# Two transformer layers on eight cores: negated maxima written straight into doubled column tiles by head group, a new order of the steps, and eleven places with identity products of TensorE

## The chip, the cores and the metric

The kernel runs on all 8 cores of one Trainium2 chip. The metric is the device time of the slowest core, in microseconds (us). Each core has five engines that run side by side, each through its own list of instructions: TensorE (PE, the products), VectorE (DVE), ScalarE (ACT, here the exponentials and gelus), GpSimd (POOL) and SyncE (SP, which issues the DMA transfers). They wait for each other with semaphores.

## The reference

Two layers are computed for x of 2 batches of 512 tokens of 128 numbers, with a context of 77 tokens per batch:

```
x = x + mha(ln(x), ln(x))            # layer 0: 16 heads of 8, softmax over 512 keys
x = x + mha(ln(x), ln(context))      # 77 keys
x = x + moe(ln(x))                   # 8 experts, gelu, hidden size 512, the best two weighted
x = ln1(x + mha(x, x, causal))       # layer 1, in halves of 256 tokens
x = ln2(x + mha(x, context))
out = ln3(x + moe(x))
```

`mha` is softmax(q k^T / sqrt(8)) v by head, with a product before and after it. The softmax subtracts each row's maximum before the exponential; any shift of a row that is the same for all of its keys gives the same result.

## The kernel before, in words

A core computes layer 0 for one batch, 512 tokens in four tiles of 128, and layer 1 for the 128 tokens that it owns. Attentions are numbered a = 0 (self, layer 0), 1 (cross, layer 0), 2 (self, layer 1) and 3 (cross, layer 1). In layer 0 an attention has two query halves h of two tiles and two pairs gp of head groups (a head group is four heads); each (a, h, gp) is an item, `ITEMS`.

What every engine does is a walk through one table written by hand, `ORDER` (L92 to L126), read into `PLAN`. A step, such as `max 0 0 1`, has a part on PE, one on DVE and sometimes one on ACT, POOL or SP; each engine does its own part of the steps in the order of the table. Most steps write their product to one of three PSUM banks (`ps_ring`), which pass from step to step in the order of the table (`RING`): PE waits until the evacuation of the step three places back has signalled `done`, and the evacuating engine waits for `written`.

An item of attention goes as follows. `max` steps: PE multiplies q and k (L635 for a = 0, 128x512; L644 and L645 with the causal mask for a = 2; L649 for cross attention), and DVE reduces the bank to maxima in `m_raw` (L936, L941). For a = 0 an item has 16 of them, two tiles x two head groups x four heads. `mcols` (L942): once all maxima of the item are there, DVE writes their negation into the one tile `m_cols`, as a rounded part (L957) and the remainder (L958); for a = 2 the maxima of two key halves are first joined (L953). `mt` (L651): PE turns that tile, and DVE adds it to a spare row of q (L967), so that the score product subtracts the maximum. `unit` (L666): PE forms the scores again (L697, or L680 and L681 for a = 2), and ACT takes their exponential (L520). The first unit of an item waits for `mt`. `av` (L727) multiplies with v, `oev`, `otr`, `aturn` and `oproj` normalise, turn and project the result, and DVE adds it to x (L990). Norms go `norma`, `normb`, `normc`, `turn`.

The table begins with 26 maxima for the first item and the second, ahead of the first unit; between the later units stand single maxima. In layer 1 the own token tile waits for the end of the last expert of layer 0 (`turn x1 1`), and from there on a single chain runs through the self attention, the cross attention (its two items one after the other), and the last experts. Those are `fc1` (L801 in layer 1, with gelu on ACT, L530), `fc2` (L812) and `rgate`, the gates, which take an exponential on ACT (L544) and another of its function tables.

## Time and profile before

| | before |
|---|---|
| median of 3 runs | 264.2 us (264.12 to 265.61) |
| profiled execution | 265.4 us, span 263.3 us (core 3; the eight cores 257.9 to 263.3) |
| PE busy | 221.4 us, 84%, 1691 products |
| DVE busy | 160.6 us, 61%, 520 instructions |
| ACT busy | 137.1 us, 52%, 249 instructions |
| POOL busy | 37.7 us, 14%, 63 instructions |
| granted TensorE clock, mean of core 3 | 0.890 of full speed |

The table is of one profiled execution on its slowest core. Busy shares are means over stages with different limits: the granted clock, the waits and the busy time of a single stretch are read from the views by stretch and in order of time.

### The profile page before, as it was taken

The page shows a single profiled execution, that of the slowest core. Times are in us where ns is not written, and L with a number is a line of the kernel's source. Part 1 is how long each engine was busy: PE and PEld are TensorE (multiplying, and loading weights), DVE is VectorE, ACT ScalarE, POOL GpSimd, SP SyncE. Part 2 cuts the span into 40 slices and gives each one's busy share as a digit, 9 for nine tenths or more (in the row PEclk, how much of TensorE's full clock was granted, in tenths as well). Part 3 has the DMA queues.
Part 4 walks back from the last instruction along what each step waited for, and adds up shares of the span by engine and source line. Part 5 has one row for each costly group of instructions (what it writes and reads, how often), then busy time and mean ns, then how long its engine had stood idle before and what let it go on. Part 6 is the DMA issues. An engine that isn't in the chain of part 4 may idle for free. (4 is left out here: it accounts for less than half of the span.)

```text
span 263.3 us, 4677 instructions; the slowest of 8 cores (257.9 to 263.3 us)
## 1 busy us (share of the span) xinstructions
PE 221.4 (84%) x1691; PEld 178.0 (68%) x1691; DVE 160.6 (61%) x520; ACT 137.1 (52%) x249; POOL 37.7 (14%) x63
## 2 busy tenths in 40 slices
PE   2996898999999978889999999999679835638891
PEld 2984346667676654559999998998667524417791
DVE  7659898998854694974551527554788143354225
ACT  8486003756678737186845858602166512306950
POOL 6046266800000310000001000000000610001000
PEclk9999556999999999897999999999799955555999
DMA  5915755400000011000300242602000000000000
GB/s 146 273 61 125 197 157 174 146 2 1 2 0 2 2 33 69 0 2 1 102 0 4 80 159 74 230 20 80 1 2 0 2 0 0 0 0 5 0 0 10
DMA packets 7390, 14.26 MB, mean 54 GB/s; under 512 B 883, under 2 KB 1736, under 8 KB 7368
## 3 DMA queue, kind: packets, MB, share of 16 engines
q1 hardware_dynamic: 7368, 13.97, 17.5%
q8 instruction: 13, 0.21, 0.3%
q14 instruction: 9, 0.07, 0.1%
HBM read 12.86 MB, written 0.07 MB: 49 GB/s over the span
## 5 line engine op out<-in xcount | busy, mean ns | idle before, releaser
L520 ACT ACTIVATE P<-ps_sc 128x1024 f32<-128x1024 f32 (+2 forms) x46 | 43.6, 986 | 36.8 <-PE ps_sc L697 36.5
L936 DVE TENSOR_REDUCE m_raw<-ps_ring 128x1 f32<-128x512 f32 (+1 forms) x96 | 52.3, 594 | 6.3 <-PE ps_ring L635 3.4
L530 ACT ACTIVATE P<-ps_sc,cols 128x256 f32<-128x256 f32 (+1 forms) x96 | 33.6, 448 | 24.0 <-PE ps_sc L799 20.6
L812 PE MATMUL ps_ring<-w,P 128*128 128x128 f32 x320 | 38.2, 275 | 0.0
L812 PEld LDWEIGHTS ps_ring<-w,P 128*128 128x128 f32 x320 | 36.9, 192 | 0.2
L635 PE MATMUL ps_ring<-k_m,q 128*128 128x512 f32 x64 | 28.6, 541 | 3.2 <-DMA k_m<-k_st 2.7
L1064 DVE SCALAR_TENSOR_TENSOR x<-ps_ring,comb,x 128x128 f32<-128x128 f32 x39 | 12.2, 347 | 28.9 <-PE ps_ring L812 27.3
L477 ACT ACTIVATE hi_part<-ps_ring,cols 128x256 fp32r<-128x256 f32 (+2 forms) x40 | 17.9, 523 | 19.5 <-PE ps_ring L595 9.8
L635 PEld LDWEIGHTS ps_ring<-k_m,q 128*128 128x128 f32 x64 | 13.4, 226 | 13.2 <-DVE m_raw L936 6.8
L727 PE MATMUL ps_o<-P,v_aug 128*32 128x256 f32 (+1 forms) x384 | 21.5, 349 | 0.2 <-ACT P L520 0.2
L697 PEld LDWEIGHTS ps_sc<-q,k_m 128*128 128x128 f32 x128 | 18.8, 196 | 3.8 <-ACT P L520 1.3
L697 PE MATMUL ps_sc<-q,k_m 128*128 128x256 f32 x128 | 21.4, 297 | 0.0
L797 PE MATMUL ps_sc<-mT_hi,w_hi 128*128 128x256 f32 x64 | 19.9, 310 | 0.0
L798 PE MATMUL ps_sc<-mT_lo,w_hi 128*128 128x256 f32 x64 | 18.7, 292 | 0.0
L799 PE MATMUL ps_sc<-mT_hi,w_lo 128*128 128x256 f32 x64 | 18.6, 291 | 0.0
L441 POOL TENSOR_SCALAR kc_m<-kc,cols 128x312 fp32r<-128x312 f32 x8 | 8.4, 1066 | 56.6 <-DVE kc L893 56.6
L727 PEld LDWEIGHTS ps_o<-P,v_aug 128*32 128x32 f32 x384 | 9.9, 109 | 7.5 <-issue 2.5
L644 PE MATMUL ps_ring<-mask_r,ident_r 128*128 128x256 f32 x32 | 11.2, 367 | 3.1 <-DVE k_m L893 2.4
L893 DVE SCALAR_TENSOR_TENSOR q<-ps_ring,cols,hi_part 128x256 fp32r<-128x256 f32 (+1 forms) x18 | 7.3, 449 | 10.4 <-ACT hi_part L477 10.0
L798 PEld LDWEIGHTS ps_sc<-mT_lo,w_hi 128*128 128x128 f32 x64 | 12.8, 200 | 0.1
L797 PEld LDWEIGHTS ps_sc<-mT_hi,w_hi 128*128 128x128 f32 x64 | 12.7, 199 | 0.1
L799 PEld LDWEIGHTS ps_sc<-mT_hi,w_lo 128*128 128x128 f32 x64 | 12.8, 199 | 0.0
(149 smaller groups left out, 361.8 us busy)
## 6 DMA issues: line engine op xcount, KB each, us to landing
w<-in_w SPq DMA_DIRECT2D x24, 256.0 KB, 3.6
watt<-in_watt SPq DMA_DIRECT2D x4, 512.0 KB, 5.4
w_raw<-in_w SPq DMA_DIRECT2D x8, 256.0 KB, 3.7
k_m<-k_st SPq DMA_DIRECT2D x8, 128.0 KB, 2.6
rows<-in_rows SPq DMA_DIRECT2D x1, 896.0 KB, 10.0
watt<-in_watt SPq DMA_DIRECT2D x4, 128.0 KB, 5.2
w_raw<-in_mask SPq DMA_DIRECT2D x2, 256.0 KB, 9.4
x<-in_x SPq DMA_DIRECT2D x1, 256.0 KB, 2.8
```

What stands on the lines that cost most here:

```text
L477: ins = act.activation(hi_part[i % HI_PARTS][:, c:c + w], bank[:, c:c + w], ACT.Identity, bias=col(bias + low[0]), scale=col(low[1]))
L520: act.activation(P[t % PRING][0:p, :, 0:w], ps_sc[t % 2][0:p, :, 0:w], ACT.Exp, scale=float(HD) ** -0.5, **hidden_keys).then_inc(wide_done, 1)
L530: ins = act.activation(dst, src, ACT.Gelu, bias=col(COL_B1 + (L * E + e) * NC + c))
L635: pe.matmul(bank[:, :], q[a][:, 2 * gp + g, q0 + t * 128:q0 + (t + 1) * 128], k_m[:, 2 * gp + g, j, :], start=True, stop=True).then_inc(ba ...
L697: ins = pe.matmul(sc[0:p, jj, i * nq:(i + 1) * nq], keys, q[a][:, g, qs], start=True, stop=True)
L727: ins = pe.matmul(ps_o[R * j:R * (j + 1), 0:nq], vals, pr, start=g == 0 and kb == 0, stop=g == 1 and kb == last)
L797: pe.matmul(dst, w_hi[e][:, m], mT_hi[:, n], start=True, stop=False)
L798: pe.matmul(dst, w_hi[e][:, m], mT_lo[:, n], start=False, stop=False)
L799: ins = pe.matmul(dst, w_lo[e][:, m], mT_hi[:, n], start=False, stop=True)
L812: ins = pe.matmul(bank[:, i * 128:(i + 1) * 128], hidden(P[t % PRING], L, c)[:, i * 128:(i + 1) * 128], w, start=c == 0, stop=c == NC - 1)
L936: dve.tensor_reduce(m_raw[i % 2][:, t, g, j:j + 1], bank[:, 0:S if a == 0 else S // HALVES], AX.X, ALU.max).then_inc(bank_done, 1)
L1064: ins = dve.scalar_tensor_tensor(x[:, t, :], bank[:, i * 128:(i + 1) * 128], comb[:, t, e:e + 1], onto[:, t, :], ALU.mult, ALU.add)
```

## The change

The maxima are reduced with a negation straight into the tile that is turned, `m_cols`, of which there are now two, by turns; the remainder L958 is dropped, so that only the rounded negated maximum is subtracted (the scores of a row are shifted by it alike). For a = 0 the maxima are ordered by head group, and `mt` has two parts, one for each head group: the first unit waits for the first part, the fifth for the second. `mcols` is left for a = 2 alone, as one minimum of two halves (`m_half`). A new step `fill` has four products of the identity with itself into a ring bank on PE, which PE itself marks as done; it stands at eleven places of the table, 14 times in all: after the first norm's turn and normb of the context, at the end of the first self attention, in the first cross attention, and ten in layer 1, six of them around `ln1`. `mT_hi` and `mT_lo` take the place of the first k staging tile. The table `ORDER` is rewritten throughout: residuals of the first layer are loaded later on POOL, `wsplit` stands between the moves of k on SP, maxima of the next item stand at other places, four more maxima of a = 2 stand ahead of `turn x1 1`, both q products, all maxima and both `mt` of a = 3 stand together, and four `fc1` stand ahead of `rgate` in layer 1.

```diff
-COUNTED = ("max", "unit", "av", "fc1", "fc2", "wsplit", "wload")
+COUNTED = ("fill", "max", "mt", "unit", "av", "fc1", "fc2", "wsplit", "wload")
...
-    qproj 0 1 1; max 0 0 1 *6; max 0 0 0 *16; max 0 0 1; mcols 0 0 0; max 0 0 1; mt 0 0 0; max 0 1 0 *2; unit 0 0 0;
+    kproj 0 1 1; max 0 0 0; vproj 0; max 0 0 0 *9; mt 0 0 0; max 0 0 1; max 0 0 0; unit 0 0 0; max 0 0 1 *2;
...
+ITEMS = [s[1:4] for s in PLAN if s[0] == "av" and s[4] == 0]
+ITEM = {it: i for i, it in enumerate(ITEMS)}
...
+        mT_hi, mT_lo = k_st[0][:, 0, :], k_st[0][:, 1, :]
...
-        m_cols = sb("m_cols", [128, HT, 2, 128], f32r)
+        m_half = [sb(f"m_half{i}", [128, HALVES, 2, GH]) for i in range(2)]
+        m_cols = [sb(f"m_cols{i}", [128, HT, 2, 128], f32r) for i in range(2)]
...
                 elif s[0] == "mt":
...
-                    pe.wait_ge(mcols_ready, ORD[("mcols",) + s[1:]] + 1)
...
+                    if a == 2:
+                        pe.wait_ge(mcols_ready, ORD[("mcols",) + s[1:4]] + 1)
+                    else:
+                        wait_done(pe, ("max", a, h, gp, 2 * GH * (part + 1) - 1 if a == 0 else n_max(a) - 1))
...
-                    if u == 0:
-                        wait_done(pe, ("mt", a, h, gp))
+                    if u == 0 or (a == 0 and u == n_units(0) // 2):
+                        wait_done(pe, ("mt", a, h, gp, 0 if u == 0 else 1))
...
+                elif s[0] == "fill":
+
+                    pe.matmul(bank[:, 0:128], ident_r[:, :], ident_r[:, :], start=True, stop=True).then_inc(bank_written, 1)
+                    for i in range(1, 4):
+                        ins = pe.matmul(bank[:, i * 128:(i + 1) * 128], ident_r[:, :], ident_r[:, :],
+                                        start=True, stop=True)
+                    ins.then_inc(signals(s)[1], 1)
...
-                    if m == 0 and i >= 2:
-                        dve.wait_ge(mcols_ready, ORD[("mcols",) + ITEMS[i - 2]] + 1)
...
+                    if m == 0:
+                        dve.wait_ge(pads_ready, 1)
+                        if i >= 2:
+                            wait_written(dve, ("mt",) + ITEMS[i - 2] + (n_mt(ITEMS[i - 2][0]) - 1,))
...
+                    if a == 0:
+                        g, t, j = m // (2 * GH), m // GH % 2, m % GH
+                        dve.tensor_reduce(heads[:, t, g, j:j + 1], bank[:, :], AX.X, ALU.max,
+                                          negate=True).then_inc(bank_done, 1)
...
                 elif s[0] == "mcols":
...
-                    link(dve.tensor_scalar(hi, raw, -1.0, None, ALU.mult))
-                    dve.scalar_tensor_tensor(lo, raw, -1.0, hi.bitcast(f32), ALU.mult,
-                                             ALU.subtract).then_inc(mcols_ready, 1)
+                    i = ITEM[s[1:]]
+                    wait_done(dve, ("max",) + s[1:] + (n_max(2) - 1,))
...
+                    dve.tensor_tensor(heads, both[0], both[1], ALU.min).then_inc(mcols_ready, 1)
```

Three places show what the new table does to an engine's list. A row has the line, the operation, what is written and read, the shape, and how many such instructions follow each other.

The first place is PE at the start of the first self attention (L635 is the score product of a maximum, L658 the turn of the maxima, L697 the scores of a unit). Before:

```order
L635 MATMUL ps_ring<-k_m,q 128x512 x24
L658 MATMUL ps_ring<-ident_r,m_cols 128x128 x4
L635 MATMUL ps_ring<-k_m,q 128x512 x2
L697 MATMUL ps_sc<-q,k_m 128x256 x4
L635 MATMUL ps_ring<-k_m,q 128x512 x2
```

After the change the same three are L646, L672 and L712, and L622 is the projection of v:

```order
L646 MATMUL ps_ring<-k_m,q 128x512
L622 MATMUL ps_ring<-watt,hT 128x128 x4
L646 MATMUL ps_ring<-k_m,q 128x512 x9
L672 MATMUL ps_ring<-ident_r,m_cols 128x128 x2
L646 MATMUL ps_ring<-k_m,q 128x512 x2
L712 MATMUL ps_sc<-q,k_m 128x256 x4
```

Twelve score products instead of 26 stand ahead of the first unit, and the turn has two products instead of four.

The second place is DVE in the self attention of layer 1, from the evacuation of k on (L936 is the reduction, L893 the evacuation of k, L967 the addition of the turned maxima). Before:

```order
L936 TENSOR_REDUCE m_raw<-ps_ring 128x1 x11
L953 TENSOR_TENSOR m_raw<-m_raw 128x8
L957 TENSOR_SCALAR m_cols<-m_raw 128x8
L958 SCALAR_TENSOR_TENSOR m_cols<-m_raw,m_cols 128x8
L936 TENSOR_REDUCE m_raw<-ps_ring 128x1
L967 TENSOR_TENSOR k_m<-ps_ring,k_m 32x2x128 x4
L893 SCALAR_TENSOR_TENSOR k_m<-ps_ring,cols,hi_part 128x256 x2
L936 TENSOR_REDUCE m_raw<-ps_ring 128x1 x10
```

After, with L965, L915 and L987 for these three, L978 for the minimum of the halves and L949 for the evacuation of v:

```order
L915 SCALAR_TENSOR_TENSOR k_m<-ps_ring,cols,hi_part 128x256 x4
L965 TENSOR_REDUCE m_half<-ps_ring 128x1 x11
L978 TENSOR_TENSOR m_cols<-m_half 128x8
L965 TENSOR_REDUCE m_half<-ps_ring 128x1 x3
L987 TENSOR_TENSOR k_m<-ps_ring,k_m 32x2x128 x4
L949 TENSOR_TENSOR v_aug<-ps_ring,rows 128x4x4x8 x4
```

The second half of k is evacuated ahead of all these maxima, the second item has six maxima behind the first minimum where it had eleven, and the evacuation of v stands between them.

The third place is PE in the last cross attention (L551 turns the norm's result, L595 is the q product, L649 the score product of a maximum, L697 the scores of a unit, L727 the product with v). Before:

```order
L551 MATMUL ps_ring<-ident,xhat 128x128
L595 MATMUL ps_ring<-qcT,watt 128x128 x2
L649 MATMUL ps_ring<-kc_m,q 128x312 x2
L658 MATMUL ps_ring<-ident_r,m_cols 128x128 x2
L595 MATMUL ps_ring<-qcT,watt 128x128 x2
L697 MATMUL ps_sc<-q,kc_m 77x128 x8
L649 MATMUL ps_ring<-kc_m,q 128x312 x2
L727 MATMUL ps_o<-P,vc_aug 32x128 x8
L658 MATMUL ps_ring<-ident_r,m_cols 128x128 x2
L697 MATMUL ps_sc<-q,kc_m 77x128 x8
```

After, with L561, L605, L660, L672, L712 and L742 for the same, and L768 and L770 for a fill:

```order
L561 MATMUL ps_ring<-ident,xhat 128x128
L768 MATMUL ps_ring<-ident_r 128x128
L770 MATMUL ps_ring<-ident_r 128x128 x3
L605 MATMUL ps_ring<-qcT,watt 128x128 x4
L660 MATMUL ps_ring<-kc_m,q 128x312
L768 MATMUL ps_ring<-ident_r 128x128
L770 MATMUL ps_ring<-ident_r 128x128 x3
L660 MATMUL ps_ring<-kc_m,q 128x312 x3
L672 MATMUL ps_ring<-ident_r,m_cols 128x128 x4
L768 MATMUL ps_ring<-ident_r 128x128
L770 MATMUL ps_ring<-ident_r 128x128 x3
L712 MATMUL ps_sc<-q,kc_m 77x128 x16
```

The two items stand side by side, step by step, with three fills between them; five more fills stand ahead of the first row, behind the projection of the self attention.

## Rows read from the trace of the kernel before

**Rows 1.** Stretches: us, busy (x) of PE, PEld, DVE, ACT, POOL; clock, DMA, GB/s.
```profile
25.00:28.00 3.00, 2.43 (x6) 0.94 (x6) 2.88 (x6) 0.00 (x0) 1.44 (x2) 0.94 0.77 173
...
28.00:44.00 16.00, 13.88 (x30) 7.72 (x31) 14.45 (x25) 0.40 (x1) 9.30 (x10) 0.50 0.54 169
...
42.30:93.00 50.70, 50.70 (x465) 35.47 (x464) 38.91 (x88) 35.53 (x42) 9.94 (x10) 0.98 0.10 32
...
130.00:180.00 50.00, 49.72 (x424) 49.15 (x424) 23.75 (x87) 27.98 (x69) 1.19 (x2) 1.00 0.25 87
...
212.00:242.60 30.60, 16.42 (x90) 12.50 (x91) 13.71 (x61) 8.06 (x20) 1.81 (x4) 0.50 0.00 1
```

**Rows 2.** Order of time, first attention: start, us, operation, count, [idle before <-releaser].
```profile
22.00 0.87 DVE L927 TENSOR_TENSOR v_aug<-ps_ring,rows 128x128 f32<-128x128 f32 x4
...
24.92 0.93 PE L635 MATMUL ps_ring<-k_m,q 128*128 128x512 f32 x3 [1.66 <-DMA k_m<-k_st]
...
25.43 3.68 DVE L936 TENSOR_REDUCE m_raw<-ps_ring 128x1 f32<-128x512 f32 x6
...
39.97 0.50 DVE L957 TENSOR_SCALAR m_cols<-m_raw 128x16 fp32r<-128x16 f32 x1
...
41.59 0.69 DVE L967 TENSOR_TENSOR q<-ps_ring,q 128x512 fp32r<-128x512 f32 x1 [0.31 <-PE ps_ring L658]
...
43.60 1.03 ACT L520 ACTIVATE P<-ps_sc 128x1024 f32<-128x1024 f32 x1 [19.27 <-PE ps_sc L697]
```

**Rows 3.** Lines, 42.3 to 93 us: count, busy us, mean ns, idle before.
```profile
L936 DVE TENSOR_REDUCE m_raw<-ps_ring 128x1 f32<-128x512 f32 x40 | 25.4, 684 | 2.8 <-PE ps_ring L635 2.7
...
L957 DVE TENSOR_SCALAR m_cols<-m_raw 128x16 fp32r<-128x16 f32 x4 | 1.8, 449 | 0.1
...
L958 DVE SCALAR_TENSOR_TENSOR m_cols<-m_raw,m_cols 128x16 fp32r<-128x16 f32 x4 | 1.2, 310 | 0.1
...
L893 DVE SCALAR_TENSOR_TENSOR q<-ps_ring,cols,hi_part 128x256 fp32r<-128x256 f32 x4 | 1.8, 480 | 2.9 <-ACT hi_part L477 2.5 <-issue 0.4
...
L658 PE MATMUL ps_ring<-ident_r,m_cols 128*128 128x128 f32 x12 | 1.5, 248 | 0.0
...
L990 DVE TENSOR_TENSOR x<-ps_ring,res 128x256 f32<-128x256 f32 x1 | 0.4, 424 | 0.8 <-PE ps_ring L748 0.8
```

**Rows 4.** Order of time, PE, score products of maxima between units.
```profile
56.10 0.63 PE L635 MATMUL ps_ring<-k_m,q 128*128 128x512 f32 x2
...
58.09 0.39 PE L635 MATMUL ps_ring<-k_m,q 128*128 128x512 f32 x1
```

**Rows 5.** Order of time, first cross attention and first expert's product.
```profile
111.95 0.17 DVE L957 TENSOR_SCALAR m_cols<-m_raw 128x16 fp32r<-128x16 f32 x1
...
119.72 0.48 PE L797 MATMUL ps_sc<-mT_hi,w_hi 128*128 128x256 f32 x1
```

**Rows 6.** Order of time, DVE, self attention of layer 1.
```profile
186.68 4.55 DVE L936 TENSOR_REDUCE m_raw<-ps_ring 128x1 f32<-128x256 f32 x11
```

**Rows 7.** Order of time, PE, last cross attention.
```profile
215.26 0.45 PE L551 MATMUL ps_ring<-ident,xhat 128*128 128x128 f32 x1 [3.29 <-DVE xhat L882]
...
216.35 1.19 PE L595 MATMUL ps_ring<-qcT,watt 128*128 128x128 f32 x4 [0.64 <-ACT qcT L496]
...
221.60 1.18 PE L595 MATMUL ps_ring<-qcT,watt 128*128 128x128 f32 x4
...
222.43 1.36 PE L697 MATMUL ps_sc<-q,kc_m 128*77 128x128 f32 x8
...
229.61 1.08 PE L727 MATMUL ps_o<-P,vc_aug 77*32 77x128 f32 x16 [0.77 <-ACT P L520]
```

**Rows 8.** Order of time, PE, last experts, behind the gates.
```profile
247.85 2.16 PE L801 MATMUL ps_sc<-mT,w 128*128 128x128 f32 x16 [1.05 <-ACT P L530]
```

**Rows 9.** Lines, PE, 120 to 210 us, at full clock for the most part.
```profile
L727 PE MATMUL ps_o<-P,v_aug 128*32 128x128 f32 x128 | 4.3, 276 | 0.2 <-ACT P L520 0.2
...
L595 PE MATMUL ps_ring<-hT,watt 128*128 128x128 f32 x8 | 1.2, 275 | 0.0
```

More of the change, by code:

```diff
@@ L74, in n_units, with n_mt @@
     return {0: 8, 1: 2, 2: 4, 3: 2}[a]
+def n_mt(a):
+    return 2 if a == 0 else 1
 def n_av(a):
@@ new lines @@
+    norma sa; normb sa; normc sa; norma ctx; turn sa; fill; normb ctx; fill; normc ctx; kproj 0 0 0; maskr;
+    turn ctx; qproj 0 1 0; qproj 0 0 0; kproj 0 0 1; qproj 0 1 1; qproj 0 0 1; ckproj 0; wsplit; kproj 0 1 0;
+    kproj 0 1 1; max 0 0 0; vproj 0; max 0 0 0 *9; mt 0 0 0; max 0 0 1; max 0 0 0; unit 0 0 0; max 0 0 1 *2;
+    unit 0 0 0; max 0 0 0 *2; unit 0 0 0; max 0 0 0; unit 0 0 0; max 0 0 0; max 0 0 1; av 0 0 0; max 0 0 0;
+    max 0 0 1 *2; av 0 0 0; mt 0 0 0; resid 0 0; max 0 0 1 *2; unit 0 0 0; wsplit; max 0 0 1; unit 0 0 0;
@@ new lines @@
+    unit 0 1 0; av 0 0 1; max 0 1 1; oev 0 0 1; max 0 1 1; unit 0 1 0; otr 0 0 1; mt 0 1 0; av 0 1 0; aturn 0 0;
+    max 0 1 1; unit 0 1 0; mt 0 1 1; max 0 1 1; oproj 0 0; unit 0 1 0 *2; wsplit; norma caq 0; max 0 1 1 *2;
+    normb caq 0; max 0 1 1; av 0 1 0; resid 0 1; unit 0 1 0; normc caq 0; unit 0 1 1; max 0 1 1; resid 1 0;
+    av 0 1 0; unit 0 1 1; av 0 1 0; oev 0 1 0; max 0 1 1; turn caq 0; max 0 1 1; unit 0 1 1 *2; otr 0 1 0; mt 0 1 1;
+    qproj 1 0 1; qproj 1 0 0; unit 0 1 1 *2; av 0 1 1 *2; max 1 0 1 *2; unit 0 1 1; max 1 0 0; unit 0 1 1;
@@ new lines @@
+    max 1 0 1; av 0 1 1; max 1 0 1; max 1 0 0 *2; av 0 1 1; max 1 0 0; oev 0 1 1; cvproj 0; otr 0 1 1; fill;
+    mt 1 0 0; aturn 0 1; mt 1 0 1; oproj 0 1; unit 1 0 0 *2; fill; norma caq 1; unit 1 0 1 *2; av 1 0 0;
+    normb caq 1; oev 1 0 0; normc caq 1; turn caq 1; otr 1 0 0; qproj 1 1 0; qproj 1 1 1; av 1 0 1; max 1 1 0;
+    oev 1 0 1; max 1 1 0; resid 1 1; otr 1 0 1; max 1 1 1; max 1 1 0; aturn 1 0; max 1 1 0; max 1 1 1; qzero;
+    max 1 1 1; mt 1 1 0; oproj 1 0; max 1 1 1; unit 1 1 0; norma moe 0; turn ctx1; mt 1 1 1; unit 1 1 0;
@@ new lines @@
+    fc1 0 1; fc2 0 1; max 2 0 1; kproj 2 0 0; fc1 0 1; max 2 0 1; fc2 0 1; max 2 0 0 *2; fc1 0 1; max 2 0 0 *2;
+    fc2 0 1 *2; wload; max 2 0 1 *2; fc1 0 1; max 2 0 0; wload; fc2 0 1; max 2 0 0; fc2 0 1; gbias 0 1; max 2 0 1;
+    max 2 0 0; turn x1 1; max 2 0 1; max 2 0 0; max 2 0 1; kproj 2 0 1; kproj 2 1 1; wload; max 2 0 0 *2;
+    max 2 0 1 *3; max 2 0 0; resid 2 0; max 2 0 0 *5; fill; wload; mcols 2 0 0; max 2 0 1 *3; mt 2 0 0; vproj 2;
+    max 2 0 1; unit 2 0 0; max 2 0 1 *2; unit 2 0 0; mcols 2 0 1; unit 2 0 0; mt 2 0 1; unit 2 0 0; av 2 0 0;
@@ new lines @@
+    unit 2 0 1; cvproj 1; unit 2 0 1; av 2 0 0; oev 2 0 0; unit 2 0 1; wload; unit 2 0 1; otr 2 0 0; ckproj 1;
+    av 2 0 1 *2; fill; oev 2 0 1; otr 2 0 1; aturn 2 0; oproj 2 0; fill *2; norma ln1; normb ln1; normc ln1;
+    fill *3; turn ln1; fill; qproj 3 0 1; qproj 3 0 0; max 3 0 1; resid 3 0; fill; max 3 0 1; max 3 0 0 *2;
+    mt 3 0 1; mt 3 0 0; fill; unit 3 0 1 *2; unit 3 0 0 *2; av 3 0 1; oev 3 0 1; av 3 0 0; otr 3 0 1; oev 3 0 0;
+    otr 3 0 0; aturn 3 0; oproj 3 0; norma ln2; normb ln2; normc ln2; wload; turn ln2; route 1 0; rsoft 1 0;
@@ L960, in _ @@
+                    heads = m_cols[i % 2][:, 0, :, :].rearrange("p g (j c) -> p g j c", c=R)[:, :, :, HR]
+                    both = [m_half[i % 2][:, kh, :, :] for kh in range(HALVES)]
+                    dve.tensor_tensor(heads, both[0], both[1], ALU.min).then_inc(mcols_ready, 1)
                 elif s[0] == "mt":
-                    a, h, gp = s[1:]
+                    a, h, gp, part = s[1:]
                     nq = 128 * q_tiles(a)
-                    maxima = bank[:, 0:2 * nq].rearrange("p (g n) -> p g n", g=2)
+                    gs = slice(2 * gp + part, 2 * gp + part + 1) if a == 0 else slice(2 * gp, 2 * gp + 2)
```

95 lines of the change are left out of this document (32 added, 63 removed).

## Prediction, made before the changed kernel ran

> **What bounds the kernel now.** I read the page first, then the clock and the busy time of each engine by stretch, then the start of the first attention in order of time, then the groups of lines inside that attention, and last the four places where TensorE (PE) stands empty. The page says that PE is busy 84% of the span; the stretches say what that mean hides. From 130 to 180 us, in the first experts, PE is full (49.72 of 50.00 us) at a granted clock of 1.00, that is 2.4 GHz, and nothing that isn't work of PE matters there [rows 1]. From 42.3 to 93 us, in the first self attention, PE is recorded as full too (50.70 of 50.70), but VectorE (DVE) has 38.91 us of work in the same stretch and is close behind it [rows 1]. Between 28 and 44 us the granted clock is 0.50, which is 1.2 GHz; DVE is busy 14.45 of 16.00 us there, and ScalarE (ACT) 0.40 [rows 1]. From 212 to 242.6 us PE works 16.42 of 30.60 us, and again at 0.50 [rows 1]. So there are two places with air: the ramp into the first attention, and everything behind 182 us, where one core has only its own 128 tokens.
>
> The ramp in order of time: the first scores come at 24.92 us, the first reduction at 25.43, and then DVE does nothing but maxima (six in 3.68 us, 0.61 each) until the negated copies at 39.97. The product that turns them is added to q at 41.59, and the first exponential begins at 43.60, after ACT was idle for 19.27 us [rows 2]. Before the first unit 26 of the 64 score products of this attention are done, though the unit itself uses the maxima of one head group only, which are eight (two tiles of four heads).
>
> **The change part by part.** Everything is costed against the profiled execution, whose own time is 265.4 us (span 263.3 us); the median of the runs shown is 264.2 us. I carry differences over to the median.
>
> *First attention.* Sixteen maxima had to be there, now the 8 of one head group, and two others stand among them in the new order: ten reductions, 10 x 0.61 = 6.1 us behind 25.43. The v projection now stands behind the first score, and its four additions cost 0.87 us on DVE [rows 2]; its four products are 0.6 us of PE at full clock (eight of that size in 1.2 us [rows 9]). The addition to q has half the width: a 128x256 addition took 0.424 us against 0.69 for 128x512 [rows 2, 3]. That is 25.43 + 6.1 + 0.87 + 0.6 + 0.4 = 33.4 us for the first unit, 8.9 us before its present place (41.59 + 0.69 = 42.3). But work isn't saved by that: 12 of the 64 score products are now done by then, where 26 were, so 14 more fall into the stretch behind it. Their price there is bounded from both sides. If PE sets the pace, one more product costs 0.24 us (two in 0.63 us, one in 0.39 [rows 4]), 3.4 us in all, and 5.5 us are left. If DVE sets it, one costs 25.4 / 40 = 0.635 us [rows 3], 8.9 us in all, and nothing is left. DVE would have in this stretch its 38.91 us, less 3.0 for the negating pairs (1.8 + 1.2 [rows 3]), plus 8.9: 44.8 us of some 56 (93 - 33.4, less the gain). That is below full, so PE is the nearer bound, but in the first 20 us after the first unit the maxima stand closer than that mean, and I take off 2 us more: **-3.5 us** (0.0 to -5.5). What is removed from DVE here costs nothing by itself where PE is full; it is counted only in the load just named.
>
> *Cross attention of the first layer.* Four pairs of mcols go, 0.17 us and a second operation like it [rows 5], about 0.36 us with each pair, on a chain in which PE waits for DVE. The first expert's product at 119.72 us [rows 5] comes 4 x 0.36 = **1.4 us** earlier. The two fills in this stretch stand where PE waits for a reduction or an exponential, and are costed at nothing; without that cover each is 4 products of a kind of which 12 took 1.5 us, 0.5 us [rows 3].
>
> *First experts.* Four more maxima of the next attention are done ahead of the turn of the second half (12 where 8 were). PE is full there [rows 1], and each puts 0.24 us on it at the least [rows 4]: **+1.0 us**. The weights' transfers and wsplit's change places on SP's queue; the first of these weights is used at 119.72 us [rows 5], so I cost that at nothing. That the k moves have another transfer between them matters only if the scores of the second pair wait; 10 maxima of the first pair lie ahead of them (6.1 us).
>
> *Self attention of the second layer.* Twenty instead of 24 maxima are left after the turn, at 4.55 / 11 = 0.41 us [rows 6], 1.6 us. The negation had three operations each time, 0.17 us for one like them [rows 5] and about 0.2 with the gap behind it, and now has one: 2 x 2 x 0.2 = 0.8 us. On the other side v's additions (0.87 us for the like ones [rows 2]) stand ahead of the last three maxima, where only the smaller ones of the cross v's stood: 0.4 us, an estimate. Sum **-2.0 us**.
>
> *Cross attention of the second layer.* The two head groups went one after the other: the q products of the first at 216.35, of the second at 221.60, 5.25 us later [rows 7]. Now the second stand right behind the first, which take 1.19 us: 4.06 us earlier. In exchange the first group's eight scores (1.36 us [rows 7]) lie ahead of the second's, which now ends last: -2.7 us. One negating pair less on that chain (0.4 us) pays for the one fill that I expect not to be hidden (0.5 us at full clock, up to 1.0 at half). **-2.7 us**. The five fills behind oproj have the 3.29 us until 215.26 as cover [rows 7]; at 0.5 to 1.0 us they take 2.5 to 5.0, and are late by 1.7 at worst.
>
> *Second experts.* Four experts' gelu now stand ahead of the table change for the gates, so the wait of 1.05 us in front of 247.85 goes [rows 8]: **-1.1 us** (0 if another takes its place).
>
> Sum: -3.5 - 1.4 + 1.0 - 2.0 - 2.7 - 1.1 = -9.7. From 264.2 that gives **254.5 us** (255.7 for a profiled execution like that of before).
>
> **The rivals.** *The fills hold the clock at 2.4 GHz in the last cross attention.* The five fills put twenty products into the place where PE goes empty at 212 us and where the clock stands at 0.50 from then on [rows 1]. At full clock a q product takes half: eight in 1.2 us against four in 1.19 [rows 7, 9], 1.2 us for the eight; sixteen av products take 4.3 / 8 = 0.54 us (128 in 4.3) against 1.08 [rows 7, 9], 1.1 for both groups; scores, turns and oproj come to another 1.1 us in the same proportion. That is 3.4 us more: 251.1 us. For it speaks that the clock rose at the start of the first attention once PE had work without gaps. Against it speaks that the clock fell near 28 us although PE had been busy 2.43 of the 3.00 us before [rows 1]. The Trainium skill, "TensorE: Matmul & The Clock Gate", section "What's actually happening", says that the throttled state is the default and that activity releases it; by that rule the fills would keep the clock up and this rival would come true. The trace of before agrees with it at 44 us, where the clock rose behind the first units, and less so near 28 us.
>
> *DVE sets the pace of the first attention.* Then the 14 maxima cost 8.9 us and the first term is 0: 258.0 us. For it: DVE is second in load, and the maxima are pushed closer together at the start. Against: 44.8 us of work in 56.
>
> *No gain: the clock stays low in the first attention.* Half the clock lasts from about 28 to 44 us now [rows 1]. With single maxima between the first units PE has gaps, and if some 20 us of units run at half speed, 10 us are lost: 264.5 us, no change. Against: behind the first units PE has scores, maxima and av ready together.
>
> *Slower: the negating reduction costs a pass of its own.* If a negated maximum costs as much more as the smallest operation of DVE, 0.17 us [rows 5], then the 52 + 20 + 4 = 76 reductions on the paths named put on 12.9 us: 264.2 - 9.7 + 12.9 = 267.4 us. The change is a loss from 9.7 / 76 = 0.13 us each on. No row of before has a negated reduction. Against it: an operation with two arithmetic steps took 0.480 us at 128x256, one with a single step 0.424 [rows 3], so a step within an operation costs little. The Trainium skill, "Vector Engine (DVE) Microarchitecture Reference", section "The handlers used by existing operations", has the negation as a sign mask that is written when the reduction is set up; by that rule this rival gains nothing, and no run shown so far can confirm it.
>
> **How the numbers follow.** The forecast has 0.50, the clock rival 0.20, DVE as bound 0.18, no gain 0.08, slower 0.04. The low end is the clock rival with PE's price for the 14 maxima (251.1 - 2.0 = 249.1); the high end is DVE as bound with a third of the second layer's 5.8 us missing (258.0 + 1.9 = 259.9). So 249.0 to 260.0 us holds some 0.85 of it. A difference of 1%, 2.6 us, is about what a measurement of this kernel can tell from none: faster by more than that 0.88, within it 0.08, slower 0.04.
>
> **What would show it.** The first exponential near 35 us instead of 43.60; the last av of the first attention about 3.5 us earlier; the first expert's product near 115 us; mean time of a negated reduction as in [rows 3]; q of both groups of the last attention side by side; granted clock in the stretch behind the five fills (0.50 in my forecast, 1.00 in the rival). The prediction is wrong if DVE shows no idle time in the first attention, or if the time won at the ramp is gone by its end.

## The result and the profile after

The changed kernel takes 256.79 us (median of 4 runs, 256.42 to 257.86) where the kernel before takes 264.16 us: a ratio of 0.9718, 95% interval 0.9681 to 0.9756, so it is faster by 2.8%. The prediction said 254.5 us, 249.0 to 260.0. Where a run below is compared, its ratio to the kernel before is the number to go by, since the medians still hold single disturbed runs.

Seven moments can be found in every trace: the first exponential, the end of the last av of the first attention, the first expert's product, the turn `x1 1`, the two additions to x behind the last two projections, and the end of VectorE's last operation. Between them lie the stages of the program. The table has their lengths in us, as the median over the eight cores of a profiled execution; the predicted column is the prediction's own term.

| stage | before | after | difference | predicted |
|---|---|---|---|---|
| to the first exponential | 42.51 | 34.20 | -8.3 | -8.9 |
| from there to the last av | 48.87 | 53.53 | +4.7 | +5.4 |
| first cross attention | 26.80 | 27.71 | +0.9 | -1.4 |
| first experts, to the turn | 61.40 | 62.95 | +1.6 | +1.0 |
| self attention, layer 1 | 29.39 | 27.05 | -2.3 | -2.0 |
| cross attention, layer 1 | 22.05 | 19.73 | -2.3 | -2.7 |
| last experts and norm | 27.30 | 26.03 | -1.3 | -1.1 |
| sum | 258.3 | 251.2 | -7.1 | -9.7 |

The page's first lines say only that the span is 8.4 us shorter with PE as busy as before, 221.7 us against 221.4:

```profile
PE 221.7 (87%) x1747; PEld 182.4 (72%) x1747; DVE 157.1 (62%) x500; ACT 136.8 (54%) x249; POOL 38.3 (15%) x64
```

Six of seven stages moved as forecast, within 0.7 us each. One did not: the first cross attention became longer, and it is 2.3 of the 2.6 us by which the sum was missed.

The stretches of the changed kernel that answer to [rows 1], with the same columns (us, busy us of PE, weight loads, DVE, ACT and POOL with their counts, granted clock, DMA share, GB/s):

```profile
25.00:28.00 3.00, 2.84 (x11) 2.54 (x11) 1.02 (x3) 0.00 (x0) 2.92 (x5) 0.50 0.87 195
28.00:44.00 16.00, 15.84 (x80) 9.87 (x79) 14.75 (x28) 3.99 (x4) 10.75 (x12) 0.70 0.67 188
42.30:89.00 46.70, 46.60 (x430) 32.51 (x422) 38.82 (x89) 30.81 (x37) 7.20 (x9) 1.00 0.08 25
...
206.50:234.00 27.50, 19.41 (x117) 15.99 (x116) 11.89 (x50) 7.11 (x16) 4.39 (x7) 0.53 0.00 1
```

Between 28 and 44 us ACT now has 3.99 us of exponentials where it had 0.40, and the clock is at 0.70 in the mean, since it rises near 37 us. From 42.3 to 89 us it is at 1.00. The last cross attention is at half clock for the most part, as before (0.53). The start in order of time, DVE first, then ACT, answers to [rows 2]:

```profile
25.96 0.69 DVE L961 TENSOR_REDUCE m_cols<-ps_ring 128x1 fp32r<-128x512 f32 x1 [1.39 <-PE ps_ring L646]
27.67 0.88 DVE L949 TENSOR_TENSOR v_aug<-ps_ring,rows 128x128 f32<-128x128 f32 x4 [1.01 <-PE ps_ring L622]
28.47 5.46 DVE L961 TENSOR_REDUCE m_cols<-ps_ring 128x1 fp32r<-128x512 f32 x9
33.85 0.41 DVE L987 TENSOR_TENSOR q<-ps_ring,q 128x256 fp32r<-128x256 f32 x1
```

```profile
35.67 1.03 ACT L530 ACTIVATE P<-ps_sc 128x1024 f32<-128x1024 f32 x1 [12.07 <-PE ps_sc L712]
37.38 3.01 ACT L530 ACTIVATE P<-ps_sc 128x1024 f32<-128x1024 f32 x3 [0.68 <-PE ps_sc L712]
44.18 1.94 ACT L530 ACTIVATE P<-ps_sc 128x1024 f32<-128x1024 f32 x2 [3.79 <-PE ps_sc L712]
```

The addition to the first half of q ends at 34.26 (33.85 + 0.41), 0.9 us behind the 33.4 that was worked out, and the first exponential begins at 35.67. Then comes what the prediction took two us off for: the first head group's four units are done quickly, and ACT is idle for 3.79 us until the maxima of the second group are there. The reduction itself costs what it did, with the negation in it (columns as in [rows 3], from 34 to 88 us):

```profile
L961 DVE TENSOR_REDUCE m_cols<-ps_ring 128x1 fp32r<-128x512 f32 x54 | 34.1, 683 | 4.9 <-PE ps_ring L646 4.8
```

683 ns against 684 [rows 3]: the negation has no price. The Trainium skill, "Vector Engine (DVE) Microarchitecture Reference", section "The handlers used by existing operations", has it as a sign mask set up with the instruction; the row agrees.

The last cross attention, PE in order of time, answers to [rows 7]:

```profile
211.16 2.05 PE L605 MATMUL ps_ring<-qcT,watt 128*128 128x128 f32 x8
...
218.30 1.24 PE L712 MATMUL ps_sc<-q,kc_m 128*77 128x128 f32 x8
219.80 1.27 PE L712 MATMUL ps_sc<-q,kc_m 128*77 128x128 f32 x8 [0.25 <-ACT P L530]
221.00 1.08 PE L742 MATMUL ps_o<-P,vc_aug 77*32 77x128 f32 x16
```

The eight q products stand together, and the scores of both items follow each other at 218.30 and 219.80, as the prediction had them.

### The profile page after: what moved, and what is told of

Read it like the earlier page. It is cut to its first block, busy times and chain, and to the rows that moved or that the text cites. A ratio compares the mean times of both kernels' runs of the same rounds, so it can differ in the third digit from the quotient of the medians.

```text
span 254.9 us, 4770 instructions; the slowest of 8 cores (252.3 to 254.9 us)
## 1 busy us (share of the span) xinstructions
PE 221.7 (87%) x1747; PEld 182.4 (72%) x1747; DVE 157.1 (62%) x500; ACT 136.8 (54%) x249; POOL 38.3 (15%) x64
## 3 DMA queue, kind: packets, MB, share of 16 engines
q1 hardware_dynamic: 7368, 13.97, 19.7%
## 4 chain that ended last, share of the span: by engine, by line
PE 70%; DVE 17%; issue 6%; ACT 4%; DMA 1%; SPq 1%; POOL 0%; DVEq 0%; POOLq 0%; ACTq 0%
PE ps_ring L834 13%; PE ps_ring L646 8%; PE ps_o L742 8%; PE ps_sc L712 7%; PE ps_sc L823 3%; PE ps_ring L605 3%; PE ps_o L567 3%; DVE k_m L915 3%; PE ps_sc L819 3%; PE ps_sc L820 3%; PE ps_sc L821 3%; PE ps_ring L561 2%; PE ps_ring L655 2%; ACT hi_part L487 2%; DVE ident_r L853 1%
## 5 line engine op out<-in xcount | busy, mean ns | idle before, releaser
L961 DVE TENSOR_REDUCE m_cols<-ps_ring 128x1 fp32r<-128x512 f32 x64 | 40.3, 682 | 6.3 <-PE ps_ring L646 6.2
L834 PE MATMUL ps_ring<-w,P 128*128 128x128 f32 x320 | 39.1, 276 | 0.0
L646 PE MATMUL ps_ring<-k_m,q 128*128 128x512 f32 x64 | 27.3, 503 | 3.6 <-DMA k_m<-k_st 3.4
L712 PE MATMUL ps_sc<-q,k_m 128*128 128x256 f32 x128 | 21.5, 297 | 0.0
L712 PEld LDWEIGHTS ps_sc<-q,k_m 128*128 128x128 f32 x128 | 19.1, 197 | 3.0 <-ACT P L530 1.0
L742 PE MATMUL ps_o<-P,v_aug 128*32 128x256 f32 (+1 forms) x384 | 21.0, 348 | 0.0
L646 PEld LDWEIGHTS ps_ring<-k_m,q 128*128 128x128 f32 x64 | 12.8, 217 | 11.3 <-issue 7.0
L819 PE MATMUL ps_sc<-k_st,w_hi 128*128 128x256 f32 x64 | 19.1, 298 | 0.1
L820 PE MATMUL ps_sc<-k_st,w_hi 128*128 128x256 f32 x64 | 17.9, 279 | 0.0
L821 PE MATMUL ps_sc<-k_st,w_lo 128*128 128x256 f32 x64 | 17.9, 279 | 0.0
L742 PEld LDWEIGHTS ps_o<-P,v_aug 128*32 128x32 f32 x384 | 10.1, 109 | 7.0 <-issue 2.7
L965 DVE TENSOR_REDUCE m_half<-ps_ring 128x1 f32<-128x256 f32 x32 | 11.8, 418 | 2.6 <-PE ps_ring L656 2.4
L655 PE MATMUL ps_ring<-mask_r,ident_r 128*128 128x256 f32 x32 | 10.0, 337 | 3.3 <-DVE k_m L915 3.2
L915 DVE SCALAR_TENSOR_TENSOR q<-ps_ring,cols,hi_part 128x256 fp32r<-128x256 f32 (+1 forms) x18 | 7.3, 449 | 8.7 <-ACT hi_part L487 8.6
L819 PEld LDWEIGHTS ps_sc<-k_st,w_hi 128*128 128x128 f32 x64 | 12.1, 188 | 0.4 <-issue 0.3
L426 POOL TENSOR_TENSOR res<-x,rows 128x256 f32<-128x256 f32 (+1 forms) x5 | 3.4, 677 | 59.4 <-DVE x L1010 21.4
```

Source lines behind the costliest of these rows:

```text
L646: pe.matmul(bank[:, :], q[a][:, 2 * gp + g, q0 + t * 128:q0 + (t + 1) * 128], k_m[:, 2 * gp + g, j, :], start=True, stop=True).then_inc(ba ...
L655: pe.matmul(bank[:, 0:256], ident_r[:, :], mask_r[:, ks], start=True, stop=False)
L712: ins = pe.matmul(sc[0:p, jj, i * nq:(i + 1) * nq], keys, q[a][:, g, qs], start=True, stop=True)
L742: ins = pe.matmul(ps_o[R * j:R * (j + 1), 0:nq], vals, pr, start=g == 0 and kb == 0, stop=g == 1 and kb == last)
L819: pe.matmul(dst, w_hi[e][:, m], mT_hi[:, n], start=True, stop=False)
L820: pe.matmul(dst, w_hi[e][:, m], mT_lo[:, n], start=False, stop=False)
```

## What went wrong in the first cross attention

All engines around the norm behind the first half of that attention, in order of time (start, us, engine, line, operation):

```profile
93.20 0.73 POOL L426 TENSOR_TENSOR res<-x,rows 128x256 f32<-128x256 f32 x1 [20.72 <-PE ps_sc L712]
...
93.68 0.25 DVE L883 BATCH_NORM_AGGREGATE mv<-stats 128x2 f32<-128x6 f32 x2
93.87 1.81 POOL L444 MEMSET k_m<- 128x2048 f32 x1
93.96 1.75 DVE L892 TENSOR_SCALAR rstd<-mv 128x2 f32<-128x2 f32 x1
...
95.74 0.17 DVE L893 TENSOR_SCALAR rstd<-rstd 128x2 int32<-128x2 int32 x1
```

An operation of DVE on two numbers per partition, 0.17 us elsewhere, lasts 1.75 us, and it ends (95.71) when POOL's clearing of 128x2048 ends (95.68). It does so on all eight cores (1.74 or 1.75 us each). The clearing is the step `qzero`. In the table of before it stood ahead of the residual of the second half on POOL; in the new table that residual stands ahead of it, waits for the projection, and so hands the clearing over at the very moment at which the norm begins. The norm is what PE waits for next:

```profile
98.45 0.41 PE L561 MATMUL ps_ring<-ident,xhat 128*128 128x128 f32 x2 [1.60 <-DVE xhat L904]
98.70 0.41 PE L750 MATMUL ps_ring<-ident,o_sb 128*128 128x128 f32 x2
99.61 3.31 PE L605 MATMUL ps_ring<-qcT,watt 128*128 128x256 f32 x8 [0.50 <-ACT qcT L506]
```

and behind these 1.60 us with PE empty the granted clock falls: it was 1.00 up to 98 us, 0.81 from there to 99.5 us and 0.60 from there to 103 us. The q products take 3.31 us for eight. One collision, two losses: that was read from the trace, and the second experiment tests it.

## The experiments

**The fills alone.** All 14 fills are taken out of the new table, nothing else moves.

```diff
-    norma sa; normb sa; normc sa; norma ctx; turn sa; fill; normb ctx; fill; normc ctx; kproj 0 0 0; maskr;
+    norma sa; normb sa; normc sa; norma ctx; turn sa; normb ctx; normc ctx; kproj 0 0 0; maskr;
...
```

> The changed kernel without its 14 fills, nothing else moved. If the fills only stand in gaps of PE and do nothing for the clock: 256.8 us, within 0.7 us, with the same granted clocks in every stretch. If they hold the clock up where the kernel before had it at 0.50 (110 to 113 us, 188 to 192 us): 258 to 260 us, with a granted clock of 0.50 back in the self attention of layer 1 or in the first cross attention. If they stand on the path: 255 us.

256.19 us, ratio 0.971 (0.9672 to 0.9748): the same. By stages the last cross attention is 0.9 us shorter without them (18.87), the self attention before it 0.3, and the last experts 0.4 longer. The granted clock was 1.00 from 184 to 206 us without fills too. In time the eleven places are worth nothing here, as the forecast had it and the clock rival had not; by the stages they cost 1.1 us in layer 1's attentions and give 0.4 back behind them.

**The clearing.** One step of POOL moves:

```diff
-    max 1 1 1; max 1 1 0; aturn 1 0; max 1 1 0; max 1 1 1; qzero;
+    max 1 1 1; max 1 1 0; aturn 1 0; max 1 1 0; max 1 1 1;
...
-    norma moe 1; normb moe 1; watt 3; gturn 0 0; fc1 0 0; normc moe 1; fc2 0 0; turn moe 1; fc1 0 0; fc2 0 0;
+    norma moe 1; normb moe 1; watt 3; gturn 0 0; fc1 0 0; normc moe 1; fc2 0 0; turn moe 1; qzero; fc1 0 0; fc2 0 0;
```

> The changed kernel with one step moved: POOL's clearing of a part of k_m, 128x2048, leaves the first cross attention, where it lies on the first operation of a norm on DVE (1.75 us where the like took 0.17), for a place in the first experts, behind the second half's turn. If that operation waited for the clearing: it takes 0.17 us again, the first expert's product comes 1.6 us earlier, and the time is 255.2 us (254.6 to 255.9). If its length has another cause: 256.8 us and the same 1.75 us.

254.44 us, ratio 0.9635 (0.9603 to 0.9667), about 2.2 us below the changed kernel. The first cross attention is 24.63 us long where it was 27.71: 3.1 us, more than expected. The operation in question, and the q products behind it, on the slowest core (DVE, then PE):

```profile
92.20 0.17 DVE L891 TENSOR_SCALAR rstd<-mv 128x2 f32<-128x2 f32 x1
92.40 0.17 DVE L892 TENSOR_SCALAR rstd<-rstd 128x2 int32<-128x2 int32 x1
```

```profile
96.28 1.96 PE L604 MATMUL ps_ring<-qcT,watt 128*128 128x256 f32 x8 [0.19 <-ACT qcT L505]
```

The operation is back at 0.17 us, and the q products take 1.96 us instead of 3.31 since the clock stays at 1.00 (95 to 103 us). 1.58 us of waiting and 1.35 us of half clock are 2.9 of the 3.1. So this stage did become shorter, and the collision hid it: 26.80 to 24.63 is -2.2 us, where the prediction had -1.4. The pairs are not all of that: the next experiment has 1.0 us for them, and the rest comes with the new order, 0.4 us of it a product of the router that now stands behind the first expert's product and is counted in the next stage (0.37 us from its start to that product at 119.72 us in the kernel before). Of the 3.1 us, 0.6 are lost again in the last cross attention, 20.37 us long where it was 19.73, as the granted clock falls sooner there on most cores.

**The negation alone.** The code of the changed kernel walks the table of before, without fills.

```diff
-    norma sa; normb sa; normc sa; norma ctx; turn sa; fill; normb ctx; fill; normc ctx; kproj 0 0 0; maskr;
+    resid 0 0; resid 0 1; norma sa; normb sa; norma ctx; normc sa; turn sa; normb ctx; normc ctx; kproj 0 1 0;
...
```

> The code of the changed kernel (negated reductions straight into two column tiles, the turn of a = 0 in two parts) walking the table of before, without fills. If the negation by itself brings what the four dropped pairs of the first cross attention (1.4 us) and the dropped operations of layer 1 (0.8 and 0.8 us) cost: 261.2 us (260 to 262.5). If the gain is all in the new order: 264.2 us. If the gain is all in the negation: 256.8 us.

261.67 us, ratio 0.9901 (0.9867 to 0.9935). The stages lost 1.0 us in the first cross attention, 1.1 in the second self attention, 0.8 in the second cross attention and 0.4 up to the last av; the remaining 4.9 us (261.67 to 256.79) come with the new order.

**Front and back of the order apart.** In one kernel the new table runs up to the end of the first self attention (`oev 0 1 1`) and the old one from there; in the other it is the reverse.

```diff
+    <new table up to "oev 0 1 1">; <the remaining steps in the order of the table before>
```

> The code of the changed kernel; the new table up to the end of the first self attention, the table of before from there on. The negation alone gave 261.7 us. If the new order of the first self attention is worth the 3.5 us by which its last av came earlier: 258.2 us (257.2 to 259.2). If what is won at the ramp is lost further back when the rest is in the old order: 261.7 us.

257.67 us, ratio 0.9729 (0.9667 to 0.9792); against the negation alone the first attention is 4.0 us shorter by the times, 4.2 by the stages (33.42 + 53.35 against 41.63 + 49.38). The gain of the ramp stays when the rest is old.

```diff
+    <table before up to "oev 0 1 1">; <the remaining steps in the order of the new table>
```

> The code of the changed kernel; the table of before up to the end of the first self attention (POOL's clearing of k_m at its old place with it), the new table from there on. If the two parts add up: 256.8 + 3.5 for the front, less about 1.6 for the clearing, so 258.7 us (257.5 to 259.7). If nearly all of the gain comes from the first self attention: 261 us or more.

260.15 us, ratio 0.9835 (0.9761 to 0.9909), 0.45 us above the expected range. The clearing is at its old place here and hits nothing that PE waits for; yet the first cross attention is 26.57 us long. Two fills of the new table's start fell behind the cut and run from 93.70 to 94.64 us on the slowest core, 0.9 us for which the cut is to blame; the rest of the difference to the 24.63 us above wasn't followed up. The first attention is 91.2 us long here and 87.7 in the changed kernel: by this pair of kernels the new front is worth 3.5 us, by the pair above 4.2. By the times it is 3.4 (260.15 to 256.79), in which the clearing, the cut's fills and the noise of the medians stand too, so the times alone do not show that the parts add up.

**More fills.** Eighteen more, ten of them around the norm ahead of the last experts.

```diff
-    av 2 0 1 *2; fill; oev 2 0 1; otr 2 0 1; aturn 2 0; oproj 2 0; fill *2; norma ln1; normb ln1; normc ln1;
-    fill *3; turn ln1; fill; qproj 3 0 1; qproj 3 0 0; max 3 0 1; resid 3 0; fill; max 3 0 1; max 3 0 0 *2;
+    av 2 0 1 *2; fill; oev 2 0 1; otr 2 0 1; fill *2; aturn 2 0; fill; oproj 2 0; fill *2; norma ln1; normb ln1;
+    normc ln1; fill *6; turn ln1; fill *2; qproj 3 0 1; qproj 3 0 0; fill; max 3 0 1; resid 3 0; fill; max 3 0 1;
...
-    otr 3 0 0; aturn 3 0; oproj 3 0; norma ln2; normb ln2; normc ln2; wload; turn ln2; route 1 0; rsoft 1 0;
+    otr 3 0 0; fill; aturn 3 0; fill; oproj 3 0; fill *7; norma ln2; normb ln2; normc ln2; wload; turn ln2; fill;
```

> The changed kernel with 18 more fills in layer 1: three more in the gaps ahead of the end of the self attention, three more behind the norm ahead of the last cross attention, two in its start, and ten in the gaps around the norm ahead of the last experts, so that PE stands empty nowhere for long from 203 to 236 us. If products without gaps hold the clock at 2.4 GHz: granted clock 1.00 in the last cross attention, about 3.4 us less there and 1 to 2 us less at the start of the last experts: 252.5 us (251.5 to 254). If the clock falls all the same, each fill that reaches into the path costs up to 0.5 us: 257 to 260 us.

258.71 us, ratio 0.9761 (0.9726 to 0.9796): by the ratios 1.1 us more than the changed kernel, with intervals that overlap, and by the stages of layer 1 1.2 us more. And yet the clock was held. PE by stretch (us, busy, clock, DMA share, GB/s), with more fills, then in the changed kernel:

```profile
208.00:210.00 2.00, 1.94 (x18) 1.00 0.00 0
210.00:216.00 6.00, 4.91 (x43) 1.00 0.00 0
216.00:222.00 6.00, 4.69 (x46) 0.84 0.01 3
222.00:230.00 8.00, 7.49 (x52) 0.50 0.01 2
```

```profile
204.00:206.00 2.00, 0.73 (x5) 1.00 0.00 0
206.00:208.00 2.00, 1.95 (x18) 1.00 0.00 0
208.00:210.00 2.00, 1.06 (x7) 0.54 0.00 0
210.00:216.00 6.00, 5.12 (x21) 0.50 0.00 0
```

On this core of the changed kernel the clock falls near 208 us, in the last of the five fills; PE had been busy 0.73 of 2.00 us from 204 to 206 us, ahead of them. This is so on three cores, where the clock falls 1.0 to 1.3 us behind the addition to x that ends the self attention. On the other five it holds until 5.0 us behind it, as on core 0, where that addition ends at 205.94 us:

```profile
209.00:211.00 2.00, 1.58 (x12) 0.98 0.00 0
211.00:215.00 4.00, 2.84 (x13) 0.50 0.00 0
```

Without fills it falls 1.4 to 1.9 us behind it on all eight. So the fills of the change did hold the clock on five cores, and still cost more than that gave: the stage takes 20.4 us on the three cores, 19.7 on the five, and 18.9 without fills. With 18 more the clock falls some 11 us behind the addition on most cores, in the scores. The last cross attention is then 18.51 us long, 0.4 less than without any fill, but the fills behind it run at half clock, 0.86 us each, and make the last stage 2 us longer. The Trainium skill, "TensorE: Matmul & The Clock Gate", section "What's actually happening", has activity release the throttle; the trace agrees with it here. The added fills stand both ahead of the five and behind them, so whether the change's came too late or were too few is not separated.

**The last cross attention in series.** The order of its two items alone goes back.

```diff
-    ...; qproj 3 0 1; qproj 3 0 0; max 3 0 1; ...; mt 3 0 1; mt 3 0 0; fill; unit 3 0 1 *2; unit 3 0 0 *2; ...
+    ...; qproj 3 0 0; max 3 0 0; fill; max 3 0 0; mt 3 0 0; qproj 3 0 1; fill; unit 3 0 0 *2; max 3 0 1 *2; ...
```

> The changed kernel with the last cross attention alone in the old order, its two items one after the other, the two fills kept. The trace shows the stretch from one projection to the next 1.7 us shorter than before, of which 0.4 us is the dropped pair, which stays dropped. By that: 258.1 us (257.5 to 258.7). By the 2.7 us of the prediction: 259.5 us. If the order of the items is worth nothing because the clock is low there: 256.8 us.

259.53 us, ratio 0.9781 (0.9701 to 0.9860): by the ratios 1.7 us are lost, and the interval is wide. The stage is sharper: 22.38 us against 19.73, so 2.65 us hang on this order, as the prediction's sum had it. The expectation's 1.7 us came from core 3 alone; there the stage takes 20.36 us in the changed kernel, as on two other cores, and 19.7 on the remaining five.

**The gates of the last experts.** `rgate` goes back behind two fc1.

```diff
-    resid 4 0; wload; fc1 1 0 *4; rgate 1 0; fc2 1 0; fc1 1 0; fc2 1 0 *2; fc1 1 0; fc2 1 0; gturn 1 0; fc1 1 0;
+    resid 4 0; wload; fc1 1 0 *2; rgate 1 0; fc1 1 0 *2; fc2 1 0; fc1 1 0; fc2 1 0 *2; fc1 1 0; fc2 1 0; gturn 1 0;
```

> The changed kernel with the gates of the last experts back behind two fc1 where they stand behind four. If the wait that went was the exponential's table change ahead of the third and fourth gelu, as the prediction has it: 257.9 us (257.4 to 258.4), with a wait of about 1 us on PE for a gelu's result back. If another wait had taken its place: 256.8 us.

260.61 us, ratio 0.9833 (0.9793 to 0.9873): the loss is 3.0 us by the ratios, and 3.6 in the stage (on six cores; 2.1 on the other two), not 1.1. PE in order of time in this kernel:

```profile
238.02 1.06 PE L833 MATMUL ps_ring<-w,P 128*128 128x128 f32 x8
241.02 1.13 PE L822 MATMUL ps_sc<-mT,w 128*128 128x128 f32 x8 [1.95 <-ACT P L539]
241.99 3.17 PE L833 MATMUL ps_ring<-w,P 128*128 128x128 f32 x16
```

and in the changed kernel:

```profile
237.71 1.06 PE L834 MATMUL ps_ring<-w,P 128*128 128x128 f32 x8
238.61 1.06 PE L823 MATMUL ps_sc<-mT,w 128*128 128x128 f32 x8
239.50 1.95 PE L834 MATMUL ps_ring<-w,P 128*128 128x128 f32 x16
```

A wait of 1.95 us comes back, for a gelu behind the two table changes, and behind it sixteen products take 3.17 us instead of 1.95: the granted clock is 0.57 from 242 to 246 us. The wait is the one that was named; its price is that of the wait and of the half clock that follows it, the same pair as in the first cross attention. The kernel before has only the 1.05 us of [rows 8], as it has sixteen products of fc2 to do in that place, where this one has eight.

**Half of the maxima's work.** The 64 reductions of the first attention read half of their row.

```diff
-                        dve.tensor_reduce(heads[:, t, g, j:j + 1], bank[:, :], AX.X, ALU.max,
+                        dve.tensor_reduce(heads[:, t, g, j:j + 1], bank[:, 0:256], AX.X, ALU.max,
```

> The changed kernel in which the 64 reductions of the first self attention read half of their row only, so that the number that is subtracted is the maximum over half of the keys; it takes 64 x 0.3 = 19 us of work from DVE and nothing from PE. If PE sets the pace of this attention and its ramp: 256.8 us, at most 1 us less. If DVE sets the pace only while the second head group is waited for (37 to 44 us, where ACT is idle for 3.79 us): 255 us (254 to 256). If DVE sets it all along: below 252 us.

253.57 us, ratio 0.9562 (0.9500 to 0.9624). The ramp is 3.0 us shorter (31.22), the rest of the attention 1.5 (52.00). So DVE does set the pace of the ramp, ten reductions of 0.3 us less, and of the short stretch in which the second head group is waited for. It doesn't set it behind that, or 19 us less would have shown. PE, busy 46.60 of 46.70 us from 42.3 to 89 us in the changed kernel, was the nearer bound for most of the attention.

**What beats both.** Three more kernels have the clearing in the first experts. The first has no fill at all:

```diff
-    fill *3; turn ln1; fill; qproj 3 0 1; qproj 3 0 0; max 3 0 1; resid 3 0; fill; max 3 0 1; max 3 0 0 *2;
+    turn ln1; qproj 3 0 1; qproj 3 0 0; max 3 0 1; resid 3 0; max 3 0 1; max 3 0 0 *2;
```

> The changed kernel with POOL's clearing in the first experts and without any fill. If the fills of the changed kernel are worth nothing: as with them, 254.4 us (253.7 to 255.1). If they hold something once the clearing is gone from the path: 255.5 us or more.

254.09 us, ratio 0.9600 (0.9553 to 0.9648): as with the fills of the change. The second has eight more fills than the change, ahead of the last cross attention and at its start:

```diff
-    av 2 0 1 *2; fill; oev 2 0 1; otr 2 0 1; aturn 2 0; oproj 2 0; fill *2; norma ln1; normb ln1; normc ln1;
-    fill *3; turn ln1; fill; qproj 3 0 1; qproj 3 0 0; max 3 0 1; resid 3 0; fill; max 3 0 1; max 3 0 0 *2;
+    av 2 0 1 *2; fill; oev 2 0 1; otr 2 0 1; fill *2; aturn 2 0; fill; oproj 2 0; fill *2; norma ln1; normb ln1;
+    normc ln1; fill *6; turn ln1; fill *2; qproj 3 0 1; qproj 3 0 0; fill; max 3 0 1; resid 3 0; fill; ...
```

> The changed kernel with the clearing in the first experts and eight more fills, all of them from the last av of the self attention of layer 1 to the q products of the cross attention, none around the norm behind it. With more fills the granted clock was seen at 1.00 until about 220 us, but eleven fills behind that, at half clock, cost what it gave. If the clock is worth what the q products and turns save (1.5 us) and the eight fills lie in gaps: 252.9 us (252.2 to 254). If each of them costs what the clock gives: 254.4 us.

253.41 us, ratio 0.9571 (0.9536 to 0.9606). The last cross attention is 17.3 us long (median of cores 4 to 7), where it was 20.4 with the clearing moved alone and 18.9 with no fill. The third has three more inside it, one behind q, one between the two turns of the maxima and one behind the second unit:

```diff
-    ...; qproj 3 0 1; qproj 3 0 0; fill; max 3 0 1; ...; mt 3 0 1; mt 3 0 0; fill; unit 3 0 1 *2; unit 3 0 0 *2; ...
+    ...; qproj 3 0 1; qproj 3 0 0; fill *2; max 3 0 1; ...; mt 3 0 1; fill; mt 3 0 0; fill; unit 3 0 1 *2; fill; ...
```

> As the kernel with eight more fills, and three more inside the last cross attention, in the gaps of PE of 0.4 to 0.8 us (behind q, between the two turns of maxima, behind the second unit). If these hold the clock to the end of the cross attention: 252.0 us, with 1.00 granted until 224 us or later. If they only stand in the way, 0.45 us each: 253.5 to 254.5 us.

Ratio 0.9549 (0.9499 to 0.9600), which is 252.3 us of 264.2 (the median of all its runs is 253.98). PE by stretch:

```profile
214.00:216.00 2.00, 2.00 (x21) 1.00 0.00 0
216.00:218.00 2.00, 1.95 (x30) 1.00 0.00 0
218.00:220.00 2.00, 1.27 (x22) 1.00 0.00 0
220.00:222.00 2.00, 0.76 (x3) 1.00 0.00 0
222.00:226.00 4.00, 0.45 (x1) 0.56 0.00 0
```

The clock holds through the whole cross attention on this core and four others, and the stage takes 16.93 us (17.5 on the remaining three). That is 2.8 us less than in the changed kernel, but 0.9 of these are the cost of the change's own fills: against the kernel with no fill (18.88) it is 1.9 us, and 0.7 of these are lost in the self attention ahead of it (27.6 us, 26.9 without fills) and 0.1 behind it. So holding the clock is worth about 1.2 us by the stages, and 1.0 with eight more fills. This and the kernel with eight more fills can't be told apart by their intervals; both are clear of the changed kernel, and neither is clear of the kernel with the clearing moved and no fill, from which they differ by 1.3 and 0.8 us by the ratios. What is clear in the times is the moved clearing; that the extra fills add to it is shown by the stages alone.

## Why the prediction was right, and where not

*The ramp, right.* First exponential 8.3 us earlier (8.9 forecast), 4.7 us given back by the 14 maxima that now lie behind it (5.4 with the two us for their crowding), -3.65 in all against -3.5. Put on the 14 alone, the price per maximum came out at 0.33 us, between the bounds of 0.24 and 0.635. Half of the maxima's work showed why it isn't 0.24: the ramp and the wait for the second head group are DVE's.

*First cross attention, wrong.* The step was that four pairs less make this stage 1.4 us shorter, with everything else in it at nothing. The pairs were worth 1.0 us (negation alone), 0.25 each instead of 0.36. What failed is the "nothing": `qzero` and `resid 1 1` change places on POOL, and the prediction, which went through SP's and PE's moved steps, did not go through POOL's. POOL then held up the norm by 1.58 us, and the half clock behind it cost 1.35. The clearing's move alone gives that back. With it gone, the new order brings another 1.1 us that no term had, 0.4 of which only moved into the next stage.

*First experts, mis-sized.* Four more maxima were priced at 0.24 us each, from score products of 128x512 in [rows 4]; the stage took 1.6 us more. A masked maximum is two products, and one takes from 0.34 us up:

```profile
178.74 0.39 PE L655 MATMUL ps_ring<-mask_r,ident_r 128*128 128x256 f32 x1
178.97 0.28 PE L656 MATMUL ps_ring<-k_m 128*128 128x256 f32 x1
179.08 0.28 PE L655 MATMUL ps_ring<-mask_r,ident_r 128*128 128x256 f32 x1
```

From 178.74 to 179.08 is 0.34 us: four of them are 1.4. With the router's 0.4, counted here now, that is a little more than the 1.6 measured.

*Layer 1, right in its main terms, with two misses that nearly cancel.* The self attention gave 2.3 (2.0), of which 1.1 is the negation's. The cross attention gave 2.3 (2.7): the order is worth 2.65 when it is undone, as forecast; the dropped pair is worth 0.8 (negation alone) where 0.4 was put, and the fills cost 0.9 where 0.5 was put (up to 1.0 at half clock). The last experts gave 1.3 (1.1). Of the last, the size was right and the price of losing it was not: undone in the new order it costs 3.6 us in its stage.

*The number.* 254.5 was 2.3 us too low, and the first cross attention is nearly all of it. That the other six terms together are off by only 0.3 us is in part luck: singly they are off by up to 0.7, some up and some down.

*The rivals.* The slower one fell with 683 against 684 ns. The one without gain fell with the clock, which was at 1.00 from 42.3 to 89 us. The clock rival did not come true for this change (0.53, and 19.73 us where it would take some 16); with eleven more fills the clock held, and that stage gave 1.9 us of the 3.4. DVE as the bound holds for the ramp, where the forecast's own sum went by DVE, and for the wait for the second head group, not for the rest of the attention.

## What to carry to other kernels

Where a table moves work, go through every engine's list, the least busy one too: a step costs nothing on an engine that is 15% busy only while it meets nothing that another engine's chain needs. A wait on PE of 1.6 to 2 us cost nearly twice its length here, as the products behind it ran at half clock, so such a wait is priced with the stretch behind it. Products that are to keep the clock up have a price of their own, and are compared with the kernel that has none: here those of the change cost more than they gave, more of them in the gaps ahead of the stretch and in its start gave about 1 us by the stages, and where the clock was already down they only took time.
